# Projection of an eight-head attention kernel: sums over all channel tiles held in PSUM, sums for the group norm read from PSUM, and full-row maxima for one head

### What is the reference?

```python
def layer0(x, w_qkv, w_proj, gamma, beta):           # x: (8, 512, 32, 32), 8 heads
    qkv = einsum('oc,bcn->bon', w_qkv, x)
    q, k, v = split into heads
    attn = softmax(einsum('bhdn,bhdm->bhnm', q, k) * hd ** -0.5)
    out = einsum('bhnm,bhdm->bhdn', attn, v).reshape(B, C, N)
    out = einsum('oc,bcn->bon', w_proj, out)
    return group_norm(out, 8 groups, gamma, beta) + x

def layer1(x, norm_w, norm_b, qkv_w, qkv_b, proj_w, proj_b):
    h = group_norm(x, 8 groups, norm_w, norm_b)
    q, k, v = conv1x1(h, qkv_w, qkv_b) split into heads
    h = attention as above
    return x + conv1x1(h, proj_w, proj_b)
```

### Which lines change?

The eight `part`/`final` tiles become eight projections of 12 matmuls each. Each one keeps its sum in its bank until all four channel tiles are in it, and is read from the bank once.

- Three tiles (`HELD`) do their first 9 matmuls in slots 14 to 28 of pair 3, in the two `m_bank`s, free after the last maxima, and in one `g_bank`. The other five start after slot 31, when `s_bank` and `g_bank` come free: 45 of the 72 early matmuls of a layer move behind the last slot. `close` orders them around the last weighted sum and the turns.
- The weighted sum of the last unit but one moves from slots 26, 27, 29, 31 to 26, 27, 28, 28, its division to slot 29, and the first turn of pair 3 to slot 30.
- The copies of `part` by ACT (8 a layer) and, in layer 1, DVE's additions of `x_f` go. Layer 1 instead adds the bias to `x_f` on ACT (4 instructions in pair 1), and DVE finishes each tile in one instruction from PSUM.
- In layer 0, ACT copies each tile from PSUM to `y` with the sum taken along, and ACT and DVE form the sums of squares and of `x*y` by halves of 512 columns; POOL no longer takes part.
- The maxima of pair 0's second head read all 128 rows of `q_a` and `k_a` in place of 64.

```diff
@@ -48,7 +48,19 @@
 LAST_V_SLOTS = (0, 5)
-PART_SLOTS = (13, 28)
+HELD = ((0, 1), (1, 1), (0, 0))
+HELD_SLOTS = (14, 28)
+LATE_SUM_SLOTS = {26: (0,), 27: (1,), 28: (2, 3)}
+LATE_DIVIDE_SLOT, LATE_TURN_SLOT = 29, 30
+PROJ_ORDER = ((0, 0), (1, 0), (3, 0), (2, 0), (0, 1), (1, 1), (2, 1), (3, 1))
+ACT_READS = (("y", 0, 0), ("square", 0, 0), ("y", 1, 0), ("square", 1, 0), ("turn", 1), ("y", 3, 0), ("square", 3, 0),
+             ("y", 2, 0), ("square", 2, 0), ("y", 0, 1), ("square", 0, 1), ("y", 2, 1), ("y", 1, 1), ("y", 3, 1),
+             ("square", 1, 1))
+DVE_READS = (("cross", 0, 0), ("cross", 1, 0), ("turn", 1), ("cross", 3, 0), ("cross", 2, 0), ("cross", 1, 1),
+             ("cross", 0, 1), ("cross", 3, 1), ("cross", 2, 1), ("square", 2, 1), ("square", 3, 1))
+CROSS_FIRST = ((1, 1), (3, 1))
+X1_BIAS_PAIR = 1
+X1_BIAS_SLOTS = {11: 0, 13: 1, 15: 2, 17: 3}
 SUM_SLOTS = {2: 0, 3: 1, 5: 2, 7: 3}
...
@@ -165,14 +175,15 @@
                     products[t].append((it, ks[0], ks[-1] + 1))
-                    if ks[-1] + 1 == size:
+                    if ks[-1] + 1 == size and it[0] != "held":
                         evict[t + 1].append(it)
         if p < PAIRS - 1:
             deal([("v", p + 1, half) for half in range(2 if p < PAIRS - 2 else 1)], 4 * 3 * CT, *V_SLOTS[p])
         if p == PAIRS - 1:
             deal([("v", p, 1)], 4 * 3 * CT, *LAST_V_SLOTS)
-            deal([("part", ot, nh) for ot in range(CT) for nh in range(NH)], 3 * (CT - 1), *PART_SLOTS)
+            for n, (ot, nh) in enumerate(HELD):
+                deal([("held", ot, nh)], 3 * (CT - 1), HELD_SLOTS[0] + 5 * n, HELD_SLOTS[0] + 5 * n + 4)
         return maxes, products, evict
...
@@ -326,7 +337,14 @@
-            return (g_free_act, ACT_FREES[item] + 1) if item[0] == "part" else (g_free, DVE_FREES[item] + 1)
+            return g_free, INDEX[item] + 1
+        def proj_bank(L, ot, nh):
+            first = INDEX[("turn", L, PAIRS - 1, 1)] % 2
+            if nh:
+                return (m_bank + s_bank)[ot]
+            return g_bank[first] if ot % 2 == 0 else g_bank[1 - first]
...
@@ -595,15 +603,31 @@
-                    rows = slice(0, P) if p else own(h)
+                    rows = slice(0, P) if p or h else own(h)
                     pe.matmul(m[:, :], q_a[rows, p % 2, h, nt * P:(nt + 1) * P], k_a[rows, p % 2, h, half_cols(mh)],
                               start=True, stop=True).then_inc(max_made, 1)
+            def project(L, ot, nh, k0, k1):
+                o, terms = proj_bank(L, ot, nh), proj_terms(ot, nh, 0, CT)
+                for k in range(k0, k1):
+                    last = pe.matmul(o[:, :], *terms[k], start=(k == 0), stop=(k == len(terms) - 1))
+                if k1 == len(terms):
+                    last.then_inc(proj_made, 1)
+            def proj_read(L, ot, nh):
+                if L:
+                    pe.wait_ge(out_ready, PROJ_INDEX[ot, nh] + 1)
+                else:
+                    pe.wait_ge(act_read, ACT_READ["y", ot, nh])
             def turn(L, p, half):
                 item = ("turn", L, p, half)
                 claim(item)
+                if p == PAIRS - 1 and half == 1:
+                    proj_read(L, 0, 0)
                 pe.wait_ge(o_read, L * UNITS + 4 * p + 3 + half)
...
@@ -743,63 +767,83 @@
                                 pe.wait_ge(*free(("qk", L, p + 1, 2)))
+                            if m == ("max", 0, 1, 0, 0):
+                                pe.wait_ge(open_rest, L * RESTS + OPEN_REST[(K1, 1)] + 1)
+                                pe.wait_ge(q_copied[1], 16 * (L * PAIRS + 1))
                             if m == ("max", p + 1, 0, 0, 1):
                                 pe.wait_ge(*free(("qk", L, p + 1, 3)))
                             maximum(of_layer(L, m))
                         if p and t in TURN_SLOTS[p]:
                             turn(L, p - 1, TURN_SLOTS[p].index(t))
+                        if p == PAIRS - 1 and t == LATE_TURN_SLOT:
+                            turn(L, p, 0)
                         for it, k0, k1 in side[t]:
                             if it == ("qk", 1, 0) and k0 == 0 and L == 0:
                                 pe.wait_ge(const_ready, 2)
                             if it[0] == "qk" and it[2] == 0 and k0 == 0:
                                 pe.wait_ge(w_low, W_DONE[(QKV, L, it[1]), CT - 1])
-                            if it == ("part", 0, 0) and k0 == 0:
-                                pe.wait_ge(w_low, W_DONE[(PROJ, L), CT - 1])
-                                pe.wait_ge(*free(("turn", L, PAIRS - 2, 1)))
+                            if it[0] == "held":
+                                if it[1:] == HELD[0] and k0 == 0:
+                                    pe.wait_ge(w_low, W_DONE[(PROJ, L), CT - 1])
+                                    pe.wait_ge(*free(("turn", L, PAIRS - 2, 1)))
+                                    pe.wait_ge(max_read, MAX_INDEX[("shift", L, PAIRS - 1, 1, 0)] + 1)
+                                project(L, it[1], it[2], k0, k1)
+                                continue
                             products(of_layer(L, it), k0, k1)
-                        if T % MT in SUM_SLOTS and T >= MT:
+                        if T % MT in SUM_SLOTS and MT <= T < ATT - MT:
                             weighted_sum(L, T // MT - 1, SUM_SLOTS[T % MT])
+                        if p == PAIRS - 1:
+                            for q in LATE_SUM_SLOTS.get(t, ()):
+                                weighted_sum(L, UNITS - 2, q)
                         if p == PAIRS - 1:
                             for mt in LAST_SUM_SLOTS.get(t, ()):
                                 last_sum(L, mt)
             def close(L):
-                turn(L, PAIRS - 1, 0)
-                for mt in range(1 + max(LAST_SUM_SLOTS[SLOTS - 1]), MT):
+                part, whole = 3 * (CT - 1), 3 * CT
+                for mt in range(1 + max(LAST_SUM_SLOTS[SLOTS - 1]), MT - 2):
                     last_sum(L, mt)
+                pe.wait_ge(p_made, (L + 1) * ATT - 1)
+                project(L, 2, 1, 0, part)
+                for mt in range(MT - 2, MT):
+                    last_sum(L, mt)
+                pe.wait_ge(*free(("turn", L, PAIRS - 1, 0)))
+                project(L, 0, 0, part, whole)
+                project(L, 1, 0, 0, whole)
                 turn(L, PAIRS - 1, 1)
-            def final(L, ot):
-                for nh in range(NH):
-                    if ot == 0:
-                        pe.wait_ge(*free(("turn", L, PAIRS - 1, nh)))
-                    products(("final", L, ot, nh))
+                pe.wait_ge(p_made, (L + 1) * ATT)
+                project(L, 3, 1, 0, part)
+                proj_read(L, 1, 0)
+                project(L, 3, 0, 0, whole)
+                pe.wait_ge(*free(("turn", L, PAIRS - 1, 1)))
+                project(L, 2, 0, 0, whole)
+                for ot in range(CT):
+                    project(L, ot, 1, part, whole)
             def group_means(n):
                 if n == 0:
-                    pe.wait_ge(squared, CT)
+                    pe.wait_ge(act_read, len(ACT_READ))
+                    pe.wait_ge(dve_read, len(DVE_READ))
                 else:
                     pe.wait_ge(sums_ready, 1)
                 means = m_bank[n][:, 0:2 * CT].rearrange("p (s c) -> p s c", s=2)
-                ins = pe.matmul(means, group_mean[:, :], (sums0, sums1)[n][:, 0:2, :], start=True, stop=bool(n))
                 if n == 0:
-                    ins = pe.matmul(means[:, 0, :], group_mean[:, :], sums0[:, 2, :], start=False, stop=True)
+                    for nh in range(NH):
+                        ins = pe.matmul(means, group_mean[:, :], sums0[:, nh, :, :], start=(nh == 0), stop=(nh == NH - 1))
+                else:
+                    ins = pe.matmul(means, group_mean[:, :], sums1[:, :, :], start=True, stop=True)
                 ins.then_inc(mean_made[n], 1)
             open_layer(0)
             attend(0)
             close(0)
-            for ot in range(CT):
-                final(0, ot)
             pe.wait_ge(max_read, MAX_INDEX[("max", 1, 0, 0, 0, 0)])
             for n in range(2):
                 group_means(n)
             open_layer(1)
             attend(1)
             close(1)
-            for ot in range(CT):
-                final(1, ot)
...
@@ -856,12 +900,6 @@
                     act.activation(o_hi[:, a, cols], g[:, :], ACT.Identity, bias=bias(L, 2 * CT + a)).then_inc(g_high, 1)
-                else:
-                    if L == 0:
-                        act.wait_ge(x_squared, a + 1)
-                    act.activation(y[:, a, cols], g[:, :], ACT.Identity, scale=UNSCALE,
-                                   bias=res_bias[:, a:a + 1] if L else no_bias[:, :]).then_inc(g_free_act, 1)
             def exps(L, T):
...
@@ -887,21 +925,40 @@
                             squares_of_x(X_SQUARE_SLOTS[t])
+                        if L and p == X1_BIAS_PAIR and t in X1_BIAS_SLOTS:
```

(157 more changed lines are left out.)

2 lines of the change are left out of this document (removed).

### What did one profiled run look like?

How to read it: one execution, slowest core, us unless ns; L and a number is a source line. 1 busy time by engine, 2 the same in 40 slices (tenths; PEclk the granted TensorE clock), 3 DMA queues, 4 the chain that set the end, 5 groups by cost and what they waited for, 6 DMA issues and landing times.

```text
span 530.2 us, 14340 instructions; the slowest of 8 cores (527.7 to 530.2 us)
## 1 busy us (share of the span) xinstructions
PE 466.2 (88%) x5272; PEld 273.1 (52%) x5272; DVE 338.0 (64%) x562; ACT 383.5 (72%) x705; POOL 312.7 (59%) x171
## 2 busy tenths in 40 slices
PE   2999989999898999998517989989999989999986
PEld 1352565557554666556202524755566546665562
DVE  2677695787768857612677676865774777572235
ACT  4656778888787987986615476877888869877750
POOL 7444576558654886564532464666477548866540
PEclk9999999999999999999959999999999999999998
DMA  7700140000000300100000100200000002000004
GB/s 219 238 22 1 29 134 3 21 21 3 2 10 17 117 2 2 61 2 2 0 1 11 31 1 22 61 3 1 22 23 1 2 21 63 3 1 2 1 3 158
DMA packets 10115, 17.74 MB, mean 33 GB/s; under 512 B 1344, under 2 KB 5440, under 8 KB 10048
## 3 DMA queue, kind: packets, MB, share of 16 engines
q1 hardware_dynamic: 10048, 16.83, 10.9%
HBM read 10.50 MB, written 2.10 MB: 24 GB/s over the span
## 4 chain that ended last, share of the span: by engine, by line
PE 66%; DVE 11%; ACT 10%; issue 10%; POOL 1%; DMA 1%; DVEq 0%; ACTq 0%; SPq 0%; POOLq 0%
PE g_bank L581 23%; PE m_bank L599 9%; PE s_bank L635 8%; PE s_bank L636 8%; PE o_bank L654 4%; PE o_bank L655 4%; PE o_bank L656 4%; DVE maxes L991 4%; ACT p_hi L874 3%; ACT p_f L873 3%; PE o_bank L689 2%; DVE w_lo L943 1%; PE g_bank L689 1%; DMA x_f<-x 1%; PE s_bank L719 1%
## 5 line engine op out<-in xcount | busy, mean ns | idle before, releaser
L485 POOL TENSOR_TENSOR p_lo<-p_f,p_hi 128x1024 f16<-128x1024 f32 x126 | 270.1, 2145 | 157.1 <-ACT p_hi L874 156.8
L991 DVE TENSOR_REDUCE maxes<-m_bank 128x1 f32<-128x512 f32 x256 | 170.2, 687 | 57.3 <-PE m_bank L599 55.4
L873 ACT ACTIVATE p_f<-s_bank 128x512 f32<-128x512 f32 x256 | 154.1, 602 | 66.3 <-PE s_bank L636 61.7
L874 ACT ACTIVATE p_hi<-s_bank 128x512 f16<-128x512 f32 x256 | 154.1, 602 | 0.0
L599 PE MATMUL m_bank<-k_a,q_a 128*128 128x512 f16 (+1 forms) x256 | 90.5, 379 | 15.9 <-DVE maxes L991 11.1
L635 PE MATMUL s_bank<-q_a,k_a 128*128 128x512 f16 x256 | 97.1, 379 | 6.3 <-ACT p_hi L874 3.6
L654 PE MATMUL o_bank<-v,p_hi 128*128 128x65 f16 x960 | 99.5, 194 | 0.2 <-issue 0.2
L655 PE MATMUL o_bank<-v,p_hi 128*128 128x64 f16 x960 | 99.6, 193 | 0.0
L656 PE MATMUL o_bank<-v,p_lo 128*128 128x65 f16 x960 | 99.2, 193 | 0.0
L636 PE MATMUL s_bank<-q_b,k_b 128*128 128x512 f16 x256 | 96.9, 378 | 0.0
L654 PEld LDWEIGHTS o_bank<-v,p_hi 128*128 128x128 f16 x960 | 88.5, 97 | 8.2 <-issue 0.5
(11 more groups left out here) (147 smaller groups left out, 683.2 us busy)
## 6 DMA issues: line engine op xcount, KB each, us to landing
w_in<-w_qkv SPq DMA_DIRECT2D x5, 768.0 KB, 6.0
x_f<-x SPq DMA_DIRECT2D x4, 512.0 KB, 7.8
proj_in<-w_proj SPq DMA_DIRECT2D x4, 512.0 KB, 5.8
k_b<-k_a SPq DMA_DIRECT2D x16, 128.0 KB, 2.3
q_a<-q_a SPq DMA_DIRECT2D x16, 128.0 KB, 2.2
out<-y SPq DMA_DIRECT2D x8, 256.0 KB, 2.2
y<-w_qkv SPq DMA_DIRECT2D x2, 768.0 KB, 14.3
w_in<-w_qkv SPq DMA_DIRECT2D x4, 192.0 KB, 6.2
```

Source lines behind the costliest of these rows:

```text
L485: pool.tensor_tensor(p_lo[:, u % 2, mt:mt + 2, :], p_f32[:, j % RING, :].rearrange("p (t n) -> p t n", t=2), p_hi[:, u % 2, mt:mt + 2, :], ...
L873: act.activation(p_f32[:, j % RING, half_cols(T % 2)], s[:, :], ACT.Exp, scale=EXP_SCALE)
L874: act.activation(p_hi[:, u % 2, T % MT, :], s[:, :], ACT.Exp, scale=EXP_SCALE).then_inc(p_made, 1)
L991: dve.tensor_reduce(maxes[:, h, mh, nt:nt + 1], m[:, :], AX.X, ALU.max).then_inc(max_read, 1)
```

### What were the times without the change?

| what | before |
|---|---|
| timed, median of 3 | 531.91 us (531.56 to 531.95) |
| the profiled execution's own time | 531.73 us |
| its span on the slowest core (4) | 530.2 us (cores: 527.7 to 530.2 us) |
| busy PE / ACT / DVE / POOL | 466.2 / 383.5 / 338.0 / 312.7 us |
| exponentials, ACT L873 and L874, 256 each | 602 ns for one |
| `p_lo`, POOL L485, two slots each | 2145 ns for one |
| chain that ended last, by engine | PE 66%, DVE 11%, ACT 10%, issue 10% |

### What happened to the run time?

The edit saved 0.94% of the run time.

The changed kernel takes 527.03 us, the median of its runs, against 531.91 us before: 0.9906 of the time before, 95% interval 0.9892 to 0.9919, so 4.9 us faster. The forecast was 523.0 us with a range of 518.0 to 528.0: the direction and the range hold, the gain is about half of the one forecast.

A forecast was written before the change was run, and what follows sets the result against it. TensorE was taken to set the pace in pair 3, busy 15.00 of 15.00 us in layer 0 and 24.59 of 25.00 in layer 1. 6.5 - 2.7 + 7 - 1.3 = 9.5 us less, taken as 9: 523.0 us, range 518.0 to 528.0.

The forecast's parts named there:

- The slots: Pair 3, both layers: 45 matmuls leaving are worth up to 9.9 us a layer; counted 6.5 us in layer 0, 7 in layer 1.
- the discount: Pair 3 slots: not all 9.9 us show, since ScalarE's exponentials and GpSimd's 15.28 us of 25 come close to the limit.
- The closes: After each layer's last exponential: returning matmuls partly fill idle time; loss of 2.7 us in layer 0, 1.3 in layer 1.
- TensorE ends about 15.3 us after the exponential: Layer 0's new close: TensorE's end by the forecast's instruction order; copies and sums by halves then bring means to about 18.9 us.
- The close of layer 0 before: Kernel before, layer 0: from the end of the last exponential to the group means, read as 16.2 us.
- The full-row maxima: Pair 0's second head: maxima on all rows cost the same columns, so no change.
- The other side: Pair 3 slots held by scores, exponentials, low parts return 2 us a layer, closes take 5: about 533 us; slower 0.06.

### Why the forecast had the direction right and the gain too large

**The main cause, and the number that shows it.** The time fell because 45 of the 72 early projection matmuls of each layer left slots that TensorE paced. From the exponential of slot 13 to that of slot 31, pair 3 takes 24.26 us in layer 0 and 22.92 us in layer 1, in place of 29.89 and 30.94: 13.7 us less. With 45 matmuls a layer put back there as load, and nothing else, the slots take 30.99 and 31.53 us and the kernel 541.9 us. Most of the gain is then paid back: the two closes are 8.2 us longer, and additions of a bias on ScalarE, which the forecast left out, cost 2.0 us in pair 1 of layer 1. Pair 0 gives back 1.6 us in the two layers, 1.2 of it by the maxima on full rows. -13.7 + 8.2 + 2.0 - 1.6 is -5.1 us, against 4.9 us measured.

**The slots: right in sum.** The forecast took 45 x 0.22 us as the upper bound for a layer and counted 6.5 and 7 us of it; the traces show 5.6 and 8.0, in sum 13.7 against 13.5. That the sum fits so closely is luck, since the misses of the two layers, -0.9 and +1.0 us, cancel. Its reason for the discount holds too. In slots 16 to 24 of layer 0 ScalarE is busy for 10.09 of 11.00 us after the change and TensorE for 10.02, so neither paces the slots alone. With one held tile fewer, nine further matmuls (1.94 us) left the slots of a layer and gave only 0.65 us. Taking the eight copies off ScalarE gave nothing as long as the matmuls stood in the slots; copies put back after the change, each a fifth longer than the old ones, take 1.8 us in layer 0 and 0.7 us in layer 1. The forecast had the layers' discounts too much alike: where ScalarE has more to do, it bites more.

**The closes: the term that was mis-sized, 4.0 us forecast and 8.2 measured.** The step that failed is "TensorE ends about 15.3 us after the exponential". It ends 17.33 us after it, in both layers. The forecast gives only this sum and not its parts, so which of them was short is not on record; the traces show what the stretch holds. The first nine moved products begin 1.1 us behind the end of the last exponential, since the code puts two key tiles of the weighted sum ahead of them and these wait 0.85 us for GpSimd, which makes the low part of two slots in 2.1 us after the second of them. From there TensorE works without a pause, so each lost tenth arrives at its end. With the products put ahead of the sum TensorE ends 1.0 us earlier in both layers, at 16.33 us, and the kernel takes 525.6 us in place of 527.0: that is half of the missed 2 us of a layer. The other half is the work itself. Behind the wait stand 69 projection matmuls at 0.216 us (14.9 us), four key tiles of the weighted sum (1.4 us) and a turn (0.4 us), 16.9 us with the last one's end. The last scores leave TensorE free 1.3 us ahead of the end of the last exponential, and two more key tiles (0.7 us) come first. So even without any wait it cannot end before 16.3 us; the forecast's 15.3 has room for 1.0 us less work than there is.

Three smaller things lie in the same term. The close of layer 0 before was read 1 us too long: the chain's exponential at 246.18 us is that of slot 30, and the last one ends at 247.65, so the means came 15.2 us after it, not 16.2. They come 20.9 us after it now, 5.7 us later. Of these, 1.3 us are given back on the way to layer 1, of which 0.9 us is a GpSimd instruction that got shorter (below). In layer 1 the last tile is done 3.2 us later than before, relative to the last exponential, and the end comes another 0.5 us later. Why is not shown. The last four tiles are finished within 2.6 us on the slowest core, and by the profile's page the median store takes 2.9 us to land against 2.2 before; but with the bias additions moved to another pair the stores take 2.2 us too, and the stretch behind the last tile stays at 2.9 us (3.1 in the changed kernel, 2.6 before):

```profile
out<-y SPq DMA_DIRECT2D x8, 256.0 KB, 2.9
```

**The additions of the bias: left out, 2.0 us.** The forecast did not price them at all. They are four instructions of 1.15 us on ScalarE in pair 1 of layer 1, and the pair goes from 50.90 to 52.92 us. Averaged over the span ScalarE is busy for 72%, but three of the four stand right behind an eviction of the next pair's keys or of a turned tile, and TensorE waits 0.80 us for the exponential behind one of them; the fourth, with no eviction right ahead of it, costs nothing. Put behind slots of pair 0 that last 3.1 to 4.3 us, the same four additions cost 0.5 us, pair 1 is back at 50.91 us and the kernel takes 525.4 us.

**The full-row maxima: "the same columns: no change" was wrong, by at least 1.2 us in the good direction.** A matmul of 64 rows takes as long as one of 128 (0.38 us both), but each change between the two delays the next start by 0.1 us. With 64 rows put back, pair 0 loses 0.57 us in layer 0 and 0.66 us in layer 1. The last 0.4 us that pair 0 of layer 1 gained is open. That the two terms which the forecast left at nothing, -2.0 and +1.6 us, nearly cancel is luck as well.

**The other side.** The forecast's way to a slower kernel was that the slots would return only 2 us a layer. They returned 5.6 and 8.0; had they returned 2, the closes as measured would have made the kernel slower.

### What carries over to other kernels?

In this kernel moving work of a full engine into a tail paid as long as the slots were paced by that engine and the tail had idle time, but the return fell with further pieces: 45 matmuls returned 5.6 and 8.0 us of 9.7, nine more only 0.65 of 1.94. Price the tail by the order of its instructions with every wait, since a tail without a pause passes each late start on to the end. And price every instruction that a change adds, even on an engine with 28% of its time free, in the slot in which it is put: the same four additions cost 2.0 us in one pair and 0.5 us in another, and within a pair one cost nothing and another 1.0 us.

### What did the runs show of the hardware?

**Changes of the row count on TensorE.** Between 512-column matmuls of 128 rows, at a granted clock of 1.00, the next start comes 0.22 us later, and over a change from 128 to 64 rows or back 0.31 us later; with two maxima between the changes it is 0.84 us in place of 0.65. The Trainium skill, page "TensorEngine Tiling (Array Packing)", section "Key Properties", says that changing the tiling mode drains TensorE; if 64 and 128 rows are two such modes, the trace agrees as far as a delay at each change goes, and that it is a drain no run here shows.

**A short GpSimd instruction that waited for VectorE.** The power that makes `rstd` is 128x4 elements. Before, both of its instances took 1.91 us, and each had a VectorE instruction with two operands in SBUF beside it (`y` and `x_f`). The first instance before, core 4, from the timelines of VectorE and GpSimd:

```profile
264.22 1.23 DVE L1109 SCALAR_TENSOR_TENSOR p_lo<-y,x_f 128x1024 f16<-128x1024 f32 x1
264.42 1.91 POOL L512 TENSOR_TENSOR rstd<-var,minus_half 128x4 f32<-128x4 f32 x1 [1.07 <-DVE var L1104]
```

After the change the first has no such neighbour and takes 1.03 us; the second still has one and takes 1.92 us. The source view of the line in the changed kernel, core 4 (duration in ns: shortest, median, longest):

```profile
L529 POOL TENSOR_TENSOR rstd<-var,minus_half x2: 1029/1473/1917, 262.7 to 268.0; 128x4 f32<-128x4 f32 x2
```

In the timeline of VectorE the long neighbour of the second instance starts ahead of it and ends 0.9 us before it does:

```profile
267.82 1.28 DVE L1202 SCALAR_TENSOR_TENSOR x_f<-y,norm_a,x_f 128x1024 f32<-128x1024 f32 x1
```

268.05 + 1.92 is 269.97, and 267.82 + 1.28 is 269.10: the remainder of 0.87 us is near the 1.03 us that the instruction takes alone (why it is 0.16 us less is open). The Trainium skill, page "SBUF — State Buffer", section "SBUF: two separate sides", describes an exclusive port pair that a VectorE instruction with two SBUF inputs and a GpSimd instruction that reads SBUF cannot hold at once, the later one waiting for the whole instruction; this trace agrees. No run puts the neighbour back; the three instances with one and the one without are the evidence. On this reading the instruction on the path became 0.9 us faster because the change took `x*y` off VectorE at that moment, which the forecast had not counted.
